# More filler before the first score, and rotary products put off longer, in an eight-core attention and FFN kernel

### What does this kernel compute?

```python
xn = _layernorm(x, axis=-1)
s = attention(xn)            # 16 heads of 64, rotary q and k, causal softmax, output projection
h = _layernorm(xn) * ln_gamma + ln_beta
y = _silu(h @ dequant(fc1_q, fc1_scales) + fc1_bias)      # 1024 -> 4096
z = y @ dequant(fc2_q, fc2_scales) + fc2_bias             # 4096 -> 1024
x = x + s * _silu(xn + 0.5 * z)
```

### What was edited?

The filler before the first score grows from 24 to 40 units. The second pair's rotary products (m = 1) go into VectorE's queue 5 groups after their projection instead of 3, the sixth pair's (m = 5) 4 instead of 3. The broadcast of the bound stands 7 units later in the filler, and the last pair's bounds 3 and 6 units later. Near the end of the filler, the third quarter of the last pair's projections changes places with the last two units of v.

```diff
@@ unit @@
                     square(m, j)
-                    later(3 if m in (1, 5) else 5, lambda: rope(m, j))
+                    later(4 if m == 5 else 5, lambda: rope(m, j))
@@ order of the filler @@
                  ("v", 3, range(0, 6)), ("t", 0, None), ("t", 1, None),
-                 ("v", 3, range(6, 8)), ("t", 2, None), ("t", 3, None)]
+                 ("t", 2, None), ("v", 3, range(6, 8)), ("t", 3, None)]
...
-                extra.append((at_pos + 84, (0.1, (lambda m: lambda: bound_bc(m))(m))))
+                extra.append((at_pos + 91, (0.1, (lambda m: lambda: bound_bc(m))(m))))
...
-                extra.append((at_pos + 28, (0.1, (lambda m: lambda: rows7(m))(m))))
-                extra.append((at_pos + 40, (0.1, (lambda m: lambda: bc7(m))(m))))
+                extra.append((at_pos + 31, (0.1, (lambda m: lambda: rows7(m))(m))))
+                extra.append((at_pos + 46, (0.1, (lambda m: lambda: bc7(m))(m))))
...
-        lead = 24.0
+        lead = 40.0
         fill_to(lead)
```

### What does the profiler show before the change?

The page is one execution under the profiler, slowest core; times in us unless marked ns, Lnnn a source line. Parts: engine busy times, 40 slices in busy tenths (PEclk is TensorE's granted clock), DMA queues, the critical chain, the costliest instruction groups (busy, mean ns, idle before and its releaser), DMA issues.

```text
span 1045.3 us, 17142 instructions; the slowest of 8 cores (1028.5 to 1045.3 us)
## 1 busy us (share of the span) xinstructions
PE 940.6 (90%) x6430; PEld 439.1 (42%) x6430; DVE 425.9 (41%) x709; ACT 492.6 (47%) x637; POOL 78.5 (8%) x162
## 2 busy tenths in 40 slices
PE   1678788899899989998789999999999999999997
PEld 0455333444454434543234444444444444444443
DVE  3475455656564646565551111000014333333333
ACT  4753566778787868877784333334410000000000
POOL 1332110101010101022000000000000000000000
PEclk9999989999999999999899999999999999999999
DMA  9764875566566666553128999765294143413111
GB/s 226 198 139 119 162 192 172 170 195 188 176 203 196 183 195 183 205 178 127 66 83 238 297 304 288 200 145 138 87 315 150 55 151 132 149 60 143 61 60 41
DMA packets 89632, 171.74 MB, mean 164 GB/s; under 512 B 8416, under 2 KB 45424, under 8 KB 88432
## 3 DMA queue, kind: packets, MB, share of 16 engines
q1 hardware_dynamic: 76768, 152.23, 46.0%
q0 software_dynamic: 12784, 18.43, 9.8%
HBM read 132.41 MB, written 37.76 MB: 163 GB/s over the span
## 4 chain that ended last, share of the span: by engine, by line
PE 74%; ACT 9%; issue 6%; DVE 5%; DMA 4%; POOL 0%; SPq 0%; DVEq 0%; ACTq 0%; POOLq 0%
PE ps L1091 21%; PE ps L1150 21%; PE ps L904 9%; PE ps L352 6%; ACT pb L875 5%; PE ps L853 5%; PE ps L1121 5%; PE ps L396 4%; DMA swp<-raw 3%; DMA xbuf<-x 1%; PE ps L597 1%; DVE raw L363 1%; ACT linv L922 1%; ACT linv L924 1%; DVE pb L886 1%
## 5 line engine op out<-in xcount | busy, mean ns | idle before, releaser
L875 ACT ACTIVATE pb<-ps,negub 128x1024 bf16<-128x1024 f32 (+1 forms) x320 | 298.4, 981 | 96.8 <-PE ps L853 95.3
L1091 PE MATMUL ps<-xn,w1t 128*128 128x512 bf16 x1024 | 221.2, 379 | 0.0
L1091 PEld LDWEIGHTS ps<-xn,w1t 128*128 128x128 bf16 x1024 | 100.1, 98 | 120.7
L1102 ACT ACTIVATE yst<-ps,b 128x512 bf16<-128x512 f32 x128 | 87.8, 687 | 130.8 <-PE ps L1091 130.8
L1165 ACT ACTIVATE tf<-tf 128x512 f32<-128x512 f32 x32 | 20.1, 629 | 258.0 <-DVE tf L1161 258.0
L352 PE MATMUL ps<-xn,wqk 128*64 128x512 bf16 x896 | 124.1, 396 | 4.3 <-DVE nm L458 2.5
L853 PE MATMUL ps<-qk,qk 64*128 64x512 bf16 (+3 forms) x640 | 102.7, 362 | 24.4 <-ACT pb L875 21.9
L1150 PE MATMUL ps<-w2a,ybuf 128*128 128x512 bf16 x512 | 115.7, 379 | 0.0
L1150 PE MATMUL ps<-w2b,ybuf 128*128 128x512 bf16 x500 | 113.1, 379 | 0.0
L904 PE MATMUL ps<-pb,v_tm 128*64 128x512 bf16 (+3 forms) x640 | 92.6, 366 | 18.2 <-DVE pb L886 13.5
L904 PE MATMUL ps<-pb,ones 128*64 128x512 bf16 (+3 forms) x640 | 89.8, 359 | 0.0
(11 more groups left out here) (106 smaller groups left out, 677.9 us busy)
## 6 DMA issues: line engine op xcount, KB each, us to landing
dqi<-fc_q SPq DMA_DIRECT2D x64, 512.0 KB, 5.3
dqs<-fc_scales SPq DMA_DIRECT2D x64, 512.0 KB, 7.1
y_spill<-yst SPq DMA_DIRECT2D x32, 512.0 KB, 6.0
ybuf<-y_spill SPq DMA_DIRECT2D x7, 2048.0 KB, 9.5
w_deq<-dqo SPq DMA_DIRECT2D x48, 256.0 KB, 2.6
xbuf<-x SPq DMA_DIRECT2D x16, 512.0 KB, 6.4
w1t<-w_deq SPq DMA_DIRECT2D x32, 256.0 KB, 6.1
xt<-x SPq DMA_DIRECT2D x16, 512.0 KB, 4.4
```

What stands on the lines that cost most here:

```text
L875: tok = SC.tick(lambda e: e.activation(fap(p, [[512, 2], [1, n]], offset=off), fap(z, [[512, 2], [1, n]], offset=off), AF.Exp, bias=bias, ...
L1091: fn = (lambda k, fc, f, tg: lambda e: e.matmul(ring[k], w1t[f % 4][:, 128 * fc:128 * (fc + 1)], xn[:, S * fc + 512 * tg:S * fc + 512 * (t ...
L1102: t_ring[k] = SC.tick((lambda k, f, tg: lambda e: e.activation(yst[f % 3][:, 512 * tg:512 * (tg + 1)], ring[k], AF.Silu, bias=b1[:, f:f + ...
```

### How fast was the old version?

| what | value |
|---|---|
| time, median of 3 runs | 1043.33 us (1041.45 to 1043.75) |
| profiled execution, its own time | 1046.82 us |
| its span on the slowest core (core 7) | 1045.3 us |
| spans of cores 0 to 7 | 1044.9, 1034.3, 1028.5, 1041.4, 1035.0, 1037.3, 1034.9, 1045.3 us |
| mean granted clock of cores 0 to 7 | 0.977, 0.982, 0.989, 0.979, 0.982, 0.982, 0.981, 0.979 |
| busy on core 7: PE, DVE, ACT | 90%, 41%, 47% of the span |
| first score, last value matmul, core 7 | about 91 us and 541 us |
| granted clock of core 7, 130 to 156 us | 0.83 |
| granted clock of core 7, 494 to 520 us | 0.80 |

### What happened to the run time?

New time over old: 0.985, so faster.

The changed kernel takes 1026.02 us (median of 4 runs, 1023.94 to 1030.67) against 1042.39 us before (4 runs, 1040.54 to 1043.75): ratio 0.985, 95% interval 0.981 to 0.989, so 16.4 us less. Its profiled execution took 1024.81 us; the eight cores' spans are 1016.7 to 1023.3 us where they were 1028.5 to 1045.3, and their mean clocks 0.988 to 0.994 where they were 0.977 to 0.989.

A forecast was written before the change was run, and what follows sets the result against it. Attention was taken as not bound by TensorE alone, which is busy about nine tenths and loses time when in-order VectorE waits for swaps. 1043.3 - 5 - 3 + 1.5 gave about 1037 us, 8 times in 10 between 1029 and 1044.

The forecast's parts named there:

- the longer lead: Before the first score: 16 units moved ahead, of which perhaps 1.5 us isn't given back in attention.
- the mechanism and the direction: In attention, VectorE waits for swaps and masks queued behind hold TensorE; later products cover most; chance of faster 0.72.
- the price of the waits: 104 to 130 and 364 to 416 us: cores 1 and 7 differ by 6.7 us; 5 saved, about 3 more.
- The moved work: 16 units ahead of the first score: TensorE work moved, not added, 3.5 to 6 us at 396 ns a matmul.
- The rival of the forecast: Attention paced by ScalarE and masks: lead comes back nowhere, filler ends earlier, stalls only moved; about 1047 us; slower 0.12.
- the reordered last units and the later bounds I price at zero: Filler's last units in new order and bounds placed later: claimed to change the time by zero.

### Why the gain was larger than forecast

The main cause of the gain is the later place of the second pair's rotary products. VectorE stood 10.3 to 17.8 us a core at rotary products (the second and the sixth pair's) whose DMA swap had not landed, and whatever was queued behind them held TensorE. With these products later and nothing else changed it stands 1.4 to 5.2 us, in the whole change 0 to 6.5 us. With the later products alone the kernel took 1038.42 us against 1046.3 (ratio 0.9917); with all of the change but them 1040.94 us against the same 1046.3 (0.9947), where the whole change has 0.985. That the second pair weighs more than the sixth is read from where the time falls. In the first pair's last three quarters they are worth 9.8 us (59.5 without them, 49.7 with them, mean of the cores), and 1.5 us in the fifth pair's last quarter, where the sixth pair's products stand.

The forecast added up 8 us from the later products, a loss of 1.5 from the longer lead, and nothing from the order and the bounds. By the ratios the 15.6 us are 8.7 from the later products alone, 2 from the lead on top of them (within the noise), and about 5 from order and bounds on top of both.

**Right: the mechanism and the direction.** The forecast said that these waits cost TensorE time and clock, by way of the masks queued behind, and that the change removes most of them. It does. On core 7 TensorE stood 4.76 us for such a mask before, and 2.49 us for a step of the bound behind the second wait; after the change it never stands over 1.0 us at a time in 104 to 156 us. Core 7's clock in 130 to 156 us goes from 0.83 to 1.00. The Trainium skill, page "TensorE: Matmul & The Clock Gate", section "HAM oscillation — how this bites in real kernels", describes a TensorE that waits for a DMA and comes back at the lower clock. The trace agrees, though here the DMA holds TensorE only by way of VectorE: with the lead alone core 5's mean granted clock was 0.80 in 104 to 130 us, where TensorE stood for 9.16 us.

**Near in size by luck: the price of the waits.** The forecast took core 1 as the core without the fault and priced the fault by the difference to core 7, 6.7 us, of which 5, and 3 more for clock. But core 1 had waited 10.9 us for swaps too, and its first pair's last quarter took 29.4 us before and 19.95 us after. So the difference between the cores leaves out what both lost, and the 3 us put on top of it were a guess that made up for this. With the later products alone the saving, mean over the cores, is 7.2 us in the first pair and 1.8 us in the fifth pair's last quarter, 9.0 against the 8 forecast; in the whole change it is 8.7 and 1.6.

**Wrongly taken by itself: the longer lead.** It was priced at 1.5 us of loss, without regard to where the products stand. (The moved work, put at 3.5 to 6 us, comes to 6.3 by the forecast's own figures: 32 matmuls of 396 ns, halved for the pairs.) Put on top of the later products it makes the first quarter end 2.9 us later and the second pair 2.7 us shorter, so it comes back; the ratio goes from 0.9917 to 0.9897, which is within the noise. By itself it is harmful: 1055.80 us against 1046.3 (ratio 1.0082). The products then follow at the same number of groups, in a place where a norm's matmul needs the bank that a copy behind the product frees, and TensorE stands 8.16 us on core 7. The rival of the forecast, a loss of about 4 us because the lead comes back nowhere, had the sign of this run, and its moved stalls, but not its main reason: the second pair was shorter there too, 52.7 us against 56.5.

**Failed: "the reordered last units and the later bounds I price at zero".** With lead and later products alone the ratio is 0.9897 (0.9869 to 0.9925), about 10.8 us; the whole change has 0.985 (0.981 to 0.989), 15.6 us by the same reckoning. The missing 5 us or so are order and bounds; the intervals just touch, but attention ends earlier on every core of the whole change (520.9 us on its latest core against 522.5 on the earliest without order and bounds). The later bounds give 2.3 us in the third to fifth pair (137.3 to 135.0, the same with the old order of the last units). In the first pair, with lead and later products but the bound in its old place, its copy stood behind a wait of 7.67 us for a swap on core 3 and held TensorE 4.51 us (with the new order as well, only core 7 had it, with 2.26 us); in the whole change, where the waits are shorter too, no core had such a stall. In the last six quarters, with lead and later products in, the two work only together: 92.6 us with neither, 93.7 with the later bounds alone, 96.7 with the new order alone, 88.2 with both. There too the queue of VectorE decides: when the bounds stood in their old places, 0.14 us of copying the bound held TensorE 3.24 us on core 1, behind products that a swap had made 1.72 us late. The forecast had seen work queued behind a waiting product hold TensorE, and yet priced moves that change what stands behind such a product at nothing: that is the error. The runs show that the two must go together; why the old order fails with later bounds is shown by one core's rows, not by a run of its own. The later bounds without the longer lead weren't measured, nor the whole change with the old lead, nor the two pairs' later products one by one; so what the lead is worth in the whole change stays open.

### What carries over to other kernels?

When one strictly ordered engine serves many short jobs, look at what stands behind each of its instructions that wait for a DMA. The price is set not by the wait alone but by what is queued behind it and needed soon by the busiest engine, be it a mask or a very short copy that frees a bank. A distance counted in groups is not a distance in time: moving filler about changes what the groups hold and how long they last, so a delay, a filler order and the place of small side jobs have to be moved together and measured together. And a core that looks better than another is no core without the fault; read its own waits before the difference is taken as the price.

### What did the runs show of the hardware?

- A wait on VectorE reached TensorE through a PSUM bank: with the lead alone, TensorE's norm matmul stood 8.16 us for a copy of 0.69 us on core 7. The Trainium skill, page "Perfetto Trace Analysis", section "Matmuls", says that independent matmul groups should rotate through different PSUM banks so that emptying one overlaps the next group's matmuls. The filler rotates two banks; in this run that gave no overlap while VectorE, which empties them, stood at a product.
- After that wait 12 projection matmuls took 2.58 us where 6 had taken 0.81 us ahead of it, 0.215 against 0.135 us each, and the mean granted clock of the stretch from 104 to 130 us was 0.87 on core 7.
- A wait on VectorE that holds nothing up costs no time: the first pair's last quarter took 19.9 to 20.0 us on all eight cores after the change, although VectorE stood 3.72 us for a swap in it on core 0 and not at all on core 4. Before, when such waits held TensorE, it took 25.9 to 30.4 us.
